# Weighted values stored as channels x points, with the probabilities as 8 rows more, and one sum for output and divisor

### What is the reference?

```python
q = queries.reshape(B, Nq, NHEAD, dh)            # 8 heads of 8 channels
k = keys.reshape(B, Nq, NHEAD, NHEAD, dh)        # batch, query, neighbour, head, channel
v = values.reshape(B, Nq, NHEAD, NHEAD, dh)
scores = jnp.einsum('bnhd,bnphd->bnhp', q, k) / jnp.sqrt(jnp.float32(dh))
attn = jax.nn.softmax(scores, axis=-1)
out = jnp.einsum('bnhp,bnphd->bnhd', attn, v).reshape(B, Nq, C)
...
h = h + mixer(layernorm(h)); h = h + experts(layernorm(h))
```

### What does the change do?

`prodv` turns from points x channels into channels x points, so that the sum over neighbours reads it in order. It gets 8 rows more, one for each head, into which the exponential writes the probabilities; the sum over neighbours then yields 64 outputs and 8 divisors, and the sum that made the divisors is gone. The scores are stored as heads x points. The reciprocal now waits for the sum over neighbours.

```diff
-        prodv = sb("prodv", [P, POINTS, CH])
-        scores = sb("scores", [P, POINTS, HEADS])
+        prodv = sb("prodv", [P, CH + HEADS, POINTS])
+        probs = prodv[:, CH:CH + HEADS, :]
+        scores = sb("scores", [P, HEADS, POINTS])
...
-                V.tensor_reduce(scores[:], prodk[:].rearrange("p k (h d) -> p k h d", d=HD), AX.X,
+                V.tensor_reduce(scores[:].rearrange("p h k -> p k h"), prodk[:].rearrange("p k (h d) -> p k h d", d=HD), AX.X,
                                 ALU.add).then_inc(scores_done, 1)
...
-                V.tensor_reduce(smax[:], scores[:].rearrange("p k h -> p h k"), AX.X, ALU.max).then_inc(max_done, 1)
+                V.tensor_reduce(smax[:], scores[:], AX.X, ALU.max).then_inc(max_done, 1)
...
-                V.tensor_tensor(shifted[:], scores[:], smax[:].unsqueeze(1).to_broadcast([P, POINTS, HEADS]),
+                V.tensor_tensor(shifted[:], scores[:], smax[:].unsqueeze(2).to_broadcast([P, HEADS, POINTS]),
                                 ALU.subtract).then_inc(shifted_ready, 1)
...
             def attend(n):
                 dve.wait_ge(probs_ready, n + 1)
-                V.tensor_tensor(prodv[:].rearrange("p k (h d) -> p k h d", d=HD),
+                V.tensor_tensor(prodv[:, 0:CH, :].rearrange("p (h d) k -> p k h d", d=HD),
                                 kv[:, :, CH:2 * CH].rearrange("p k (h d) -> p k h d", d=HD),
-                                probs[:].unsqueeze(3).to_broadcast([P, POINTS, HEADS, HD]), ALU.mult).then_inc(av_done, 1)
-                V.tensor_reduce(den[:], probs[:].rearrange("p k h -> p h k"), AX.X, ALU.add).then_inc(den_done, 1)
+                                probs.rearrange("p h k -> p k h").unsqueeze(3).to_broadcast([P, POINTS, HEADS, HD]),
+                                ALU.mult).then_inc(av_done, 1)
 
             def attend_sum(n):
                 dve.wait_ge(av_done, n + 1)
-                V.tensor_reduce(av[:], prodv[:].rearrange("p k c -> p c k"), AX.X, ALU.add).then_inc(avsum_done, 1)
+                V.tensor_reduce(av[:], prodv[:], AX.X, ALU.add).then_inc(avsum_done, 1)
 
             def attend_recip(n):
-                dve.wait_ge(den_done, n + 1)
-                V.reciprocal(rden[:], den[:]).then_inc(rden_done, 1)
+                dve.wait_ge(avsum_done, n + 1)
+                V.reciprocal(rden[:], av[:, CH:CH + HEADS]).then_inc(rden_done, 1)
```

More of the change, by code:

```diff
@@ L198, in build @@
         prodk = sb("prodk", [P, POINTS, CH])
-        prodv = sb("prodv", [P, POINTS, CH])
-        scores = sb("scores", [P, POINTS, HEADS])
+        prodv = sb("prodv", [P, CH + HEADS, POINTS])
+        probs = prodv[:, CH:CH + HEADS, :]
+        scores = sb("scores", [P, HEADS, POINTS])
         smax = sb("smax", [P, HEADS])
-        shifted = sb("shifted", [P, POINTS, HEADS])
-        probs = sb("probs", [P, POINTS, HEADS])
-        den = sb("den", [P, HEADS])
+        shifted = sb("shifted", [P, HEADS, POINTS])
         rden = sb("rden", [P, HEADS])
-        av = sb("av", [P, CH])
+        av = sb("av", [P, CH + HEADS])
         H = [sb(f"H{k}", [P, TOKT, CH]) for k in range(2)]
@@ L279, in build @@
         av_done = sem("av_done")
-        den_done = sem("den_done")
         avsum_done = sem("avsum_done")
@@ L782, in exponential @@
                 act.wait_ge(shifted_ready, n + 1)
-                nc.scalar.activation(probs[:], shifted[:], ACT.Exp, scale=SM_SCALE).then_inc(probs_ready, 1)
+                nc.scalar.activation(probs, shifted[:], ACT.Exp, scale=SM_SCALE).then_inc(probs_ready, 1)
             def normalize1(s, par, tiles):
@@ L1141, in attend @@
                 dve.wait_ge(probs_ready, n + 1)
-                V.tensor_tensor(prodv[:].rearrange("p k (h d) -> p k h d", d=HD),
+                V.tensor_tensor(prodv[:, 0:CH, :].rearrange("p (h d) k -> p k h d", d=HD),
                                 kv[:, :, CH:2 * CH].rearrange("p k (h d) -> p k h d", d=HD),
-                                probs[:].unsqueeze(3).to_broadcast([P, POINTS, HEADS, HD]), ALU.mult).then_inc(av_done, 1)
-                V.tensor_reduce(den[:], probs[:].rearrange("p k h -> p h k"), AX.X, ALU.add).then_inc(den_done, 1)
+                                probs.rearrange("p h k -> p k h").unsqueeze(3).to_broadcast([P, POINTS, HEADS, HD]),
+                                ALU.mult).then_inc(av_done, 1)
             def attend_sum(n):
                 dve.wait_ge(av_done, n + 1)
-                V.tensor_reduce(av[:], prodv[:].rearrange("p k c -> p c k"), AX.X, ALU.add).then_inc(avsum_done, 1)
+                V.tensor_reduce(av[:], prodv[:], AX.X, ALU.add).then_inc(avsum_done, 1)
             def attend_recip(n):
-                dve.wait_ge(den_done, n + 1)
-                V.reciprocal(rden[:], den[:]).then_inc(rden_done, 1)
+                dve.wait_ge(avsum_done, n + 1)
+                V.reciprocal(rden[:], av[:, CH:CH + HEADS]).then_inc(rden_done, 1)
             def attended(n, par, t):
-                dve.wait_ge(avsum_done, n + 1)
                 dve.wait_ge(rden_done, n + 1)
                 V.tensor_tensor(H[par][:, t, :].rearrange("p (h d) -> p h d", d=HD),
-                                av[:].rearrange("p (h d) -> p h d", d=HD),
+                                av[:, 0:CH].rearrange("p (h d) -> p h d", d=HD),
                                 rden[:].unsqueeze(2).to_broadcast([P, HEADS, HD]), ALU.mult).then_inc(h_ready, 1)
```

### Where does the old version spend its time?

One profiled execution on the slowest core, in us unless ns is written; L12 is line 12 of the kernel. 1 busy time (PEld: TensorE's weight loads), 2 busy tenths in 40 slices (PEclk: granted clock), 3 DMA queues, 4 the chain that ended last, 5 costly groups with the idle time before them and its releaser, 6 DMA issues.

```text
span 1687.2 us, 29228 instructions
## 1 busy us (share of the span) xinstructions
PE 1365.2 (81%) x8672; PEld 1098.0 (65%) x8672; DVE 1393.3 (83%) x4178; ACT 717.0 (42%) x1937; POOL 1142.7 (68%) x1052
## 2 busy tenths in 40 slices
PE   2344576888979798897889888897989889999897
PEld 1344475766858586775768676675768676767564
DVE  4387898989999987999799897999799999998422
ACT  0213325353544545353453635453354536463532
POOL 4777787777777777677767777677767777673000
PEclk9966789998999999999999999999999999999999
DMA  3333434333333333233333423333333423231000
GB/s 116 100 121 88 125 88 124 89 103 107 103 112 104 114 90 107 94 102 112 111 93 100 127 83 108 96 103 112 109 99 95 129 86 108 87 106 44 6 5 10
DMA packets 75346, 160.81 MB, mean 95 GB/s; under 512 B 38689, under 2 KB 40225, under 8 KB 72993
## 3 DMA queue, kind: packets, MB, share of 16 engines
q0 software_dynamic: 49152, 134.28, 27.4%
q1 hardware_dynamic: 26016, 24.39, 4.7%
HBM read 154.09 MB, written 4.51 MB: 94 GB/s over the span
## 4 chain that ended last, share of the span: by engine, by line
PE 34%; DVE 20%; issue 20%; POOL 20%; ACT 4%; DMA 2%; DVEq 1%; SPq 0%; POOLq 0%; ACTq 0%
POOL G L425 19%; PE kv L483 7%; PE ring L608 5%; DVE G L1100 4%; PE pA L451 3%; PE ring L596 2%; PE ring L587 2%; PE ring L583 2%; PE pA L538 2%; PE pB L538 2%; DVE g L1115 2%; PE ring L610 2%; DMA G<-in_fm_rows,idx 1%; DVE hats L1075 1%; PE tbank L472 1%
## 5 line engine op out<-in xcount | busy, mean ns | idle before, releaser
L425 POOL DMA_INDIRECT G<-in_fm_rows,idx x1024 | 1062.9, 1038 | 369.9 <-issue 307.0
L483 PE MATMUL kv<-wkv,sT 128*128 128x128 f32 x2048 | 302.3, 309 | 188.3 <-DVE prodv L1142 180.8
L483 PEld LDWEIGHTS kv<-wkv,sT 128*128 128x128 f32 x2048 | 281.5, 220 | 219.5 <-DVE prodv L1142 115.0
L1100 DVE TENSOR_TENSOR G<-G,w 128x512 f32<-128x512 f32 x432 | 291.6, 680 | 37.4 <-DMA G<-in_fm_rows,idx 37.4
L831 ACT ACTIVATE a<-ring,b 128x384 f32<-128x384 f32 x288 | 165.6, 579 | 192.9 <-PE ring L587 118.2
L777 ACT ACTIVATE G<-G,w 128x64 f32<-128x64 f32 x640 | 161.0, 335 | 179.5 <-DMA G<-in_fm_rows,idx 179.0
L768 ACT ACTIVATE sT<-tbank 128x512 f32<-128x512 f32 x256 | 137.1, 586 | 134.2 <-PE tbank L472 134.0
L1115 DVE TENSOR_TENSOR g<-G 128x512 f32<-128x512 f32 x256 | 173.5, 680 | 0.4 <-ACT G L777 0.4
L583 PE MATMUL ring<-X,w 128*128 128x384 f32 x288 | 126.2, 547 | 44.3 <-DVE states L1220 19.3
L472 PE MATMUL tbank<-ident,g 128*128 128x128 f32 x1024 | 139.5, 281 | 18.1 <-DVE g L1115 18.0
L472 PEld LDWEIGHTS tbank<-ident,g 128*128 128x128 f32 x1024 | 123.4, 148 | 32.8 <-DVE g L1115 19.6
(11 more groups left out here) (134 smaller groups left out, 2184.8 us busy)
## 6 DMA issues: line engine op xcount, KB each, us to landing
qc<-in_qcorn SPq DMA_DIRECT2D x16, 1024.0 KB, 5.7
G<-in_fm_rows,idx POOLq DMA_INDIRECT x1024
out<-fin SPq DMA_DIRECT2D x32, 96.0 KB
corner_w<-in_wtab SPq DMA_DIRECT2D x1, 1024.0 KB, 6.9
out<-fin SPq DMA_DIRECT2D x16, 64.0 KB
w<-in_w_in SPq DMA_DIRECT2D x2, 192.0 KB, 2.5
H<-in_txt SPq DMA_DIRECT2D x16, 19.2 KB
out<-fin SPq DMA_DIRECT2D x16, 19.2 KB
```

The source lines that it names most:

```text
L425: nc.gpsimd.indirect_dma_start(out=G[:, t, k * 4 * CH:(k + 1) * 4 * CH], out_offset=None, in_=fm_rows, in_offset=bass.IndirectOffsetOnAxis ...
L483: mm = nc.tensor.matmul(kv[:, k, :], sT[t % 2][:, k, :], wkv[:], start=True, stop=True)
L1100: V.tensor_tensor(view, view, w4[par][:, t, 4 * k:4 * (k + PIECE)].unsqueeze(2).to_broadcast([P, 4 * PIECE, CH]), ALU.mult).then_inc(g_wei ...
```

### What were the times without the change?

| what | value |
|---|---|
| time, median of 3 | 1691.66 us (1689.19 to 1694.51) |
| profiled execution: time, span | 1689.02 us, 1687.2 us |
| mean granted TensorE clock | 0.942 |
| VectorE busy | 1393.3 us (83%) |
| TensorE matmul busy | 1365.2 us (81%) |
| GpSimd busy | 1142.7 us (68%) |
| ScalarE busy | 717.0 us (42%) |

### What was expected?

VectorE's work was taken as the bound: 0.43 us saved in each of 128 tiles, 55 us, 39 us at 70%, gives about 1652 us if the strided write is free, otherwise about 1683. Predicted 1653 us, range 1630 to 1688.

### What happened to the run time?

New time over old: 1.0045, so close to no change.

The changed kernel takes 1703.3 us in the median of 20 executions (1689.8 to 1710.5), against 1694.0 us (1687.1 to 1700.6) for the kernel before. The ratio is 1.0045, with a 95% interval of 1.0023 to 1.0067: slower by 0.45%. Timed once more, later, with 7 executions, the ratio was 1.0082 (1.0054 to 1.0109).

A forecast was written before the change was run, and what follows sets the result against it.

The forecast's parts named there:

- The sum over neighbours, read in order: VectorE's attention sum: reading 576 elements in order instead of 512 strided takes 0.27 us less per tile.
- The divisor's sum: VectorE's separate sum making the divisors goes whole, with the next instruction starting 0.17 us after it.
- The maximum: VectorE's maximum of 262 ns now reads in order, perhaps 0.04 us less.
- The strided write: Weighted values written 8 elements apart: free, somewhat likelier, about 1652 us; or 0.34 us per tile, about 1683 us.
- costs nothing: Case where writing weighted values 8 elements apart is free, held somewhat likelier: about 1652 us.
- The scores' write: The score sum's strided write of 64 elements was given no cost.
- The step that failed: VectorE's work taken as the bound, with only about 70% of its saving as saved time: 55 us gives 39.
- The case of the prediction in which the write costs 0.34 us: Weighted values' write costs like the strided read; 0.09 us per tile left, 8 us at 70%: about 1683 us.
- The way to a slower kernel that was named: Strided write's 0.34 us falls ahead of `kv`'s release, adding 43 us less part of the savings: 1705 us; slower 0.10.
- The reciprocal's wait: The reciprocal must follow the sum over neighbours: perhaps 0.05 us more per tile.

The follow-up runs named there:

- extra instruction and wait: Changed kernel with the write in order, an unread VectorE instruction ahead of the multiply, and GpSimd's corner multiply waiting for both scans: 1694.4 us, ratio 0.9995.

### Why was the prediction wrong?

The prediction was faster by 2.4%, 1653 us, with 1630 to 1688 us as its range. The measured outcome is 1703.3 us, slower by 0.45% (ratio 1.0045, 1.0023 to 1.0067).

**The main cause.** The multiply of values by probabilities now writes 8 elements apart and takes 1072 ns instead of 679 ns. With this write put back in order, and the rest of the change kept, the kernel took 0.9956 of the time before (0.9936 to 0.9977): the strided write costs about 15 us and turned a gain into a loss. About half of it (0.40 of 0.89%) is lost in a collision. Once per image GpSimd multiplies the corner features by their weights (4.5 us, both operands in SBUF), and a VectorE instruction with two SBUF operands that meets it stands still (5.11 us for 0.68 in image 12). In every second image this falls near a scan of the mixer. If VectorE is caught ahead of that scan, TensorE waits for the scan's PSUM bank (3.12 us in one image), the next image's indices come 3 to 4 us late, and the image takes 101.5 us or more instead of 96.4 to 100.8 (a late scan, for short). With a single wait that keeps GpSimd's multiply behind the scan the changed kernel fell to a ratio of 1.0005 (0.9984 to 1.0027). A kernel with the write in order and 0.30 us of other VectorE work added per tile had the late scan in all four images looked at, and fell with the same wait from 1.0058 (1.0040 to 1.0077) to 0.9995 (0.9977 to 1.0013).

Why the strided write brings the late scan is read from starts, not tested by itself. GpSimd's multiply started no earlier than 0.57 us behind VectorE's last 0.68 us instruction with two SBUF operands ahead of that scan in the kernel before, 0.33 us behind it with the write in order, and from 0.48 us ahead of it to 0.07 us behind it in six of the eight images looked at of the changed kernel, and three of these had the late scan. The longer multiply of the attention pushes that VectorE instruction back by 0.29 us (2.25 to 2.54 us), and the load of GpSimd's operand, which sets the multiply's earliest start, was issued 0.5 us earlier than in the kernel before.

**VectorE's savings, sized.** The sum over neighbours, read in order, was taken at 0.27 us less and measured 0.29 (1016 to 730 ns). The divisor's sum at 0.17 us went as said. The maximum was taken at 0.04 and measured 0.05 us. These terms held.

**The strided write.** The prediction had no row for it, held "costs nothing" somewhat likelier, and took the strided read's 0.34 us for the other case. It costs 0.39 us. Taking that case as the likelier one would have been the better use of the rows, since a read that is strided was shown to cost. Read or written, a stride had a price here: 1016 ns with the read 64 elements apart and 1072 ns with the write 8 apart, against 679 ns for the score sum and the multiply in order. The scores' write, also 8 apart but only 64 elements out of a sum over 512, cost nothing (682 for 679 ns), as the prediction had it.

**The step that failed.** It is "I take VectorE's work as the bound, but only about 70% of what it saves as saved time". Even without the strided write's price, with 63 us less busy time on VectorE, the kernel gained 0.44%, 7.5 us: 12%, not 70%. 51 us of the 63 came back as longer waits of VectorE, 40 of them for TensorE. The case of the prediction in which the write costs 0.34 us, 1683 us, fails by the same step: 28 us less busy time went with a slower kernel. A busy share of 83% beside one of 81%, with waits both ways, said that neither engine alone is the bound; a share of 70% had no row behind it. And the sum had no term for GpSimd: that an instruction of another engine can block VectorE ahead of a critical one (5.11 us for 0.68 in image 12), and that a longer VectorE instruction can bring that about, was left out.

**The way to a slower kernel that was named.** It was that the write's cost comes ahead of the release of `kv`, for which TensorE's projection already waits, and that the kernel ends at 1705 us. The time is right by luck, and the mechanism is not shown: with 0.30 us of VectorE time per tile put ahead of that multiply the kernel took 1707.6 us and with it behind the multiply 1704.9 us, no difference that the intervals show, and in the change's profile TensorE's wait for the multiply fell from 180.8 to 171.9 us.

**The reciprocal's wait** for the sum over neighbours was priced at 0.05 us and costs nothing that shows: with the old layout and only the two sums merged, wait included, the kernel took 0.9945 of the time before.

What stays open: about 8 us between the changed kernel with the late scan kept away (1.0005) and the one with the write in order (0.9956). Part may be the wait itself: with it the four images looked at took 99.5 to 100.1 us, against 97.0 to 98.6 with the write in order. The rest may be the write's remaining price on VectorE. Open too is why merging the two sums alone gains as much as it does, and what moved the load of GpSimd's operand.

### What carries over to other kernels?

Price a new layout on both sides: here the write that went strided cost 0.39 us and the strided read that went away 0.34. Where three engines wait for each other, don't turn saved busy time into time by a percentage; look for the once-per-round events that block another engine, note by how much they miss the critical instruction (here 0.57 us before the change, nothing after it) and what holds them there (here the landing of a load), and ask which side of it the change pushes them to. If a kernel's executions spread wider after a change (21 us here, against 13), compare the periods of single rounds before means of groups; a wait on the blocking engine can hold the event in place (in the two kernels here it took off 0.4% to 0.8% and 0.63%).

### What did the runs show of the hardware?

- A VectorE write of 512 float32 elements, 8 elements apart, took 1072 ns; in order 679 to 683 ns. A strided write of a sum's 64 outputs cost nothing (682 for 679 ns).
- While GpSimd multiplied two operands in SBUF (4.5 us), one VectorE instruction stood still in each of its 16 executions, in all ten traces, and took 2.23 to 5.42 us (L1117 with extra instruction and wait: 5.42 us for 0.68). Most had two operands in SBUF; VectorE instructions with one SBUF operand and two constants stood too (L1065, 128 elements, 4.24 us for 0.22). A scan from PSUM (1.01 us) and sums (0.73 us for the one over neighbours) ran on. In some executions GpSimd waited as well: in the changed kernel's image 10 its multiply took 5.16 us for 4.52, and the `g` sum begun 0.02 us ahead of it 0.67 us.
- The recorded starts do not tell who waits. With the `g` sum 0.02 us ahead GpSimd waited (1057.62 us in the changed kernel's trace), with 0.03 us VectorE did (1249.40 us, 5.11 us for 0.68), and with 0.27 us VectorE too (303.11 us, 5.37 us).
- TensorE's matmul for the offsets did not pass the matmuls ahead of it: in the twelve images with a late scan it began 5.15 to 7.75 us behind its operand, in the 28 others looked at 1.75 to 2.48 us.
- These blocks land on whatever VectorE has next, so the mean of a small group moves without any change to it: the group L1276, 54 elements, has a mean of 882 ns before, where an undisturbed instruction of that line takes 0.21 us in the trace after. In total they were the same before and after, 66.7 and 65.5 us (sums of the 16 long instructions).
- The mean granted TensorE clock went with the time within the changed kernel: 0.930 to 0.933 in the ten executions of 1704 us and more, 0.933 to 0.939 in the ten others. Which is cause and which effect is not shown. Between kernels it does not explain the times: the changed kernel and the one with the corner multiply held back have the same median, 0.933.
